# s1 and s2 from one product, a re-dealt start-up, and a new order of the first two row products in a graph attention kernel

### Which function is being tuned?

```python
h = jnp.maximum(_layernorm(x, axis=-1), 0.0)      # x: 8192 x 128, f32
def _L0_gnn_ref(x, adj, W, a):                    # called with h; adj: 8192 x 8192, int32
    h = x @ W                                     # W: 128 x 128
    s1 = h @ a1
    s2 = h @ a2
    e = leaky_relu(s1[:, None] + s2[None, :], 0.2)
    scores = jnp.where(adj > 0, e, NEG_INF)
    attention = jax.nn.softmax(scores, axis=1)
    return jax.nn.elu(attention @ h)
x = x + _L0_gnn_ref(h, adj, W, a)
```

### What was edited?

s1 and s2 come from one product (16 columns of the stationary operand for each), turned by one transpose for a quarter; the product that repeats s2 on all partitions for the rows is now one of its own, and the four s1 products with their four sets of transposes go. For that, rows of adj, x and out are dealt to partitions in another order, and each transfer of x and out in the finish becomes four of 32 partitions. Statistics of the next quarter of x are put between dependent small operations of VectorE. GpSimd normalises odd groups, ScalarE even ones; VectorE evacuates nine groups (five before). VectorE makes three low parts (six before), GpSimd the rest. Two edge operations are cut in two halves with other work between. In the first pair's second half, parity 1 starts after four groups of parity 0 and follows with two groups to one.

```diff
-    x_tiles = x.rearrange("(n l m r) f -> n m l r f", l=4, m=32, r=2)
+    x_tiles = x.rearrange("(n h l e o r) f -> n h o e l r f", h=2, l=4, e=8, o=2, r=2)
     x_quarters = x.rearrange("(g i p m) f -> g p i m f", g=NQ, p=P, m=GP)
-    out_tiles = out.rearrange("(n l m r) f -> n m l r f", l=4, m=32, r=2)
-    adj_view = adj.rearrange("(n l s e r) (g c) -> g r s n e l c", l=4, s=NS, e=8, r=2, g=NQ)
+    out_tiles = out.rearrange("(n h l e o r) f -> n h o e l r f", h=2, l=4, e=8, o=2, r=2)
+    adj_view = adj.rearrange("(n h l e o r) (g c) -> g r h o n e l c", h=2, l=4, e=8, o=2, r=2, g=NQ)
...
-        s2_ps = [acc_plus[0], acc_minus[0]]
-        s1_ps = [acc_plus[1], acc_plus[1], acc_minus[1], acc_plus[1]]
+        s_ps = [acc_plus[0], acc_minus[0]]
+        s2row_ps = acc_plus[1]
...
-        POOL_GROUPS = (2, 3, 6, 7, 10, 11, 14, 15)
-        DVE_EVACS = (9, 10, 11, 13, 15)
-        LOW_DVE = (0, 9, 11, 13, 14, 15)
+        POOL_GROUPS = (1, 3, 5, 7, 9, 11, 13, 15)
+        DVE_EVACS = (4, 8, 9, 10, 11, 12, 13, 14, 15)
+        LOW_DVE = (0, 14, 15)
...
+        def load_xres(eng, n):
+            for s in range(NS):
+                eng.dma_start(xres[32 * s:32 * s + 32, :, :], x_tiles[n, s // 2, s % 2, :, :, :, :])\
+                    .then_inc(xres_landed, 16)
+        def store_result(eng, n):
+            for s in range(NS):
+                eng.dma_start(out_tiles[n, s // 2, s % 2, :, :, :, :], result[32 * s:32 * s + 32, :, :])\
+                    .then_inc(result_stored, 16)
...
+            for g in range(NQ):
+                load_x(sp, 1, (g,), x_followed[g])
...
             def s2_rows(i):
-                act.wait_ge(s2_turned_parts, i + 1)
-                act.activation(s2row[:, 512 * i:512 * (i + 1)].rearrange("p (m b k) -> p m k b", k=NK, b=32),
-                               s2_ps[i % 2][:, :].rearrange("p (m k b) -> p m k b", k=NK, b=32),
+                act.wait_ge(s2row_mm, i + 1)
+                act.activation(s2row[:, 512 * i:512 * (i + 1)].rearrange("p (m b k) -> p m b k", k=NK, b=32),
+                               s2row_ps[:, :].rearrange("p (m k b) -> p m b k", k=NK, b=32),
                                ACT.Copy).then_inc(s2_copied, 1)
...
             normalise(0)
-            normalise(1)
+            normalise(2)
             spread_wa()
-            root(1)
             evacuate(0)
             evacuate(1)
+            root(1)
+            evacuate(2)
+            evacuate(3)
             normalise(4)
-            evacuate(2)
-            normalise(5)
-            evacuate(3)
+            normalise(6)
             root(2)
-            evacuate(4)
+            evacuate(5)
+            s2_rows(0)
+            evacuate(6)
             normalise(8)
-            evacuate(5)
-            evacuate(6)
-            normalise(9)
+            evacuate(7)
             root(3)
-            evacuate(7)
-            evacuate(8)
-            normalise(12)
-            normalise(13)
-            s2_rows(0)
-            evacuate(12)
             act.wait_ge(weights_step, 3)
             act.activation(small[:, 3:4], small[:, 2:3], ACT.Sqrt, scale=float(F)).then_inc(bound_root, 1)
+            normalise(10)
+            normalise(12)
+            normalise(14)
             act.wait_ge(minus_one, 1)
             act.activation(small[:, 11:12], small[:, 7:8], ACT.Exp)
...
-            s2_rows(2)
             act.wait_ge(bscaled_ready, 1)
             act.activation(bexp[:, :, :], bexp[:, :, :], ACT.Copy, scale=FP16_TOP).then_inc(bexp_ready, 1)
-            s2_rows(3)
+            den_highs(0)
             high_parts(0)
-            den_highs(0)
+            s2_rows(2)
             signs(0, 1, (0,))
             high_parts(1)
             signs(0, 1, (1,))
             high_parts(2)
+            s2_rows(3)
...
+            taken = [0] * (XP + 1)
+            def statistics(i, count):
+                for k in range(taken[i], min(taken[i] + count, NQ * GP) if i < XP else 0):
+                    g, m = k // GP, k % GP
+                    if i < 2 and m == 0:
+                        dve.wait_ge((x_started, x_followed)[i][g], 16)
+                    elif i >= 2 and k == 0:
+                        dve.wait_ge(x_landed[i], 16 * NQ)
+                    dve.bn_stats(stats[:, NQ * (GP * i + m) + g, :], x_sb[:, i, g, m, :]).then_inc(stats_taken, 1)
+                    taken[i] = k + 1
+            def after(ins, ahead, count=1):
                 step[0] += 1
                 ins.then_inc(stats_step, 1)
+                statistics(ahead, count)
                 dve.wait_ge(stats_step, step[0])
             def variances(i):
                 part = slice(i * NB // XP, (i + 1) * NB // XP)
...
+                ahead = i + 1 if i else XP
+                statistics(i, NQ * GP)
+                statistics(ahead, 1)
+                dve.wait_ge(stats_taken, NQ * GP * (i + 1))
...
-                after(dve.tensor_tensor(ln[:, 0, part], mean_e, mean_o, ALU.add))
+                after(dve.tensor_tensor(ln[:, 0, part], mean_e, mean_o, ALU.add), ahead, 0)
                 after(dve.scalar_tensor_tensor(ln[:, 6, part], ln[:, 4, part], 0.25, ln[:, 4, part],
-                                                 ALU.mult, ALU.mult))
+                                                 ALU.mult, ALU.mult), ahead)
                 dve.scalar_tensor_tensor(ln[:, 1, part], ln[:, 5, part], 1.0 / F, ln[:, 6, part],
                                          ALU.mult, ALU.add).then_inc(var_ready, 1)
+                statistics(ahead, 3)
             def inverse_roots(i):
                 part = slice(i * NB // XP, (i + 1) * NB // XP)
+                ahead = i + 1 if i else XP
                 dve.wait_ge(root_ready, i + 1)
...
+            def s_turn(i):
+                dve.wait_ge(s_mm, i + 1)
+                dve.transpose(s_turned[:, 16 * i:16 * (i + 1), :],
+                              s_ps[i % 2][:, :].rearrange("p (j b) -> p j b", b=32))\
+                    .then_inc(s_turned_parts, 1)
...
             variances(0)
             inverse_roots(0)
             weights()
-            for i in range(1, XP):
-                variances(i)
-                inverse_roots(i)
+            variances(1)
+            inverse_roots(1)
+            weights_largest()
+            variances(2)
+            evacuate((4,))
+            inverse_roots(2)
+            variances(3)
+            evacuate((8,))
+            inverse_roots(3)
+            s_turn(0)
             evacuate((9,))
+            first_edges(0, 2, 0)
             evacuate((10,))
-            s2_turn(0)
             evacuate((11,))
-            s1_turn(0)
-            weights_largest()
+            s_turn(1)
+            evacuate((12,))
             evacuate((13,))
-            s2_turn(1)
+            bound()
+            s1_copy((0,))
+            evacuate((14,))
             evacuate((15,))
-            s1_copy((0,))
-            bound()
-            s2_turn(2)
+            first_edges(0, 2, 1)
+            s_turn(2)
+            s_turn(3)
+            s2_largest()
             column_means()
-            s2_turn(3)
-            s2_largest()
-            first_edges(0)
             s2_shifts()
             def scaled_factors(gr):
                 dve.wait_ge(high_ready, 2 * gr + 2)
                 low_part(dve, gr, 1).then_inc(low_dve, 1)
-            codes(0, 0)
             dve.wait_ge(bscaled_ready, 1)
             scaled_factors(0)
+            codes(0, 0)
             masks(0, 0, first=True)
-            s1_turn(1)
+            s1_copy((1, 2, 3))
             low(0)
             scaled_factors(1)
-            s1_turn(2)
             scaled_factors(2)
             first_edges(1)
-            s1_turn(3)
             scaled_factors(3)
-            codes(0, 1)
-            s1_copy((1, 2, 3))
-            scaled_factors(4)
-            scaled_factors(5)
             dve.wait_ge(mean_mm, 1)
             dve.tensor_copy(mean_h[:, :], mean_ps).then_inc(mean_step, 1)
+            codes(0, 1)
+            scaled_factors(4)
             masks(0, 1, first=True)
+            scaled_factors(5)
             scaled_factors(6)
             first_edges(2)
             scaled_factors(7)
             masks(0, 2)
             first_edges(3)
             scaled_factors(10)
-            low(9)
             scaled_factors(11)
             scaled_factors(12)
-            low(11)
             codes(0, 3)
             scaled_factors(13)
             masks(0, 3)
             scaled_factors(14)
-            low(13)
             scaled_factors(15)
             low(14)
+            edges(1, 0, (0,))
             low(15)
-            edges(1, 0)
+            edges(1, 0, (1,))
             codes(1, 0)
             masks(1, 0)
...
+            def s_along(i):
                 wait_evacuated(pe, GP * i + GP - 1)
+                pe.wait_ge(wa_ready, 2)
                 if i >= 2:
+                    pe.wait_ge(s_turned_parts, i - 1)
                 for g in range(NQ):
```

(177 more changed lines are left out.)

39 lines of the change are left out of this document (15 added, 24 removed).

### What did one profiled run look like?

One profiled execution on the slowest core, in us unless ns is written; L12 is line 12 of the kernel. 1 busy time (PEld: TensorE's weight loads), 2 busy tenths in 40 slices (PEclk: granted clock), 3 DMA queues, 4 the chain that ended last, 5 costly groups with the idle time before them and its releaser, 6 DMA issues.

```text
span 981.0 us, 24297 instructions
## 1 busy us (share of the span) xinstructions
PE 948.7 (97%) x8473; PEld 832.5 (85%) x8597; DVE 870.5 (89%) x1184; ACT 640.3 (65%) x813; POOL 718.9 (73%) x1042
## 2 busy tenths in 40 slices
PE   4889899999999999999999999999999999999997
PEld 3467788888888888888888888888888888888886
DVE  7899988988998898889889988898899888988893
ACT  5987666776666667766666677666666766666670
POOL 5395888768777986877789768777886877778800
PEclk9999999999999999999999999999999999999999
DMA  7445998879888987988898879888977988898820
GB/s 255 181 185 216 353 346 301 292 270 350 296 303 304 341 296 287 332 305 290 309 344 297 294 252 365 300 297 315 342 291 279 317 326 290 298 335 309 303 94 16
DMA packets 92606, 281.44 MB, mean 287 GB/s; under 512 B 48432, under 2 KB 56752, under 8 KB 60848
## 3 DMA queue, kind: packets, MB, share of 16 engines
q0 software_dynamic: 76800, 251.84, 70.4%
q1 hardware_dynamic: 15792, 29.44, 8.2%
HBM read 276.89 MB, written 4.19 MB: 287 GB/s over the span
## 4 chain that ended last, share of the span: by engine, by line
PE 89%; DVE 3%; ACT 3%; POOL 2%; issue 1%; DMA 1%; SPq 0%; DVEq 0%; ACTq 0%
PE acc_plus L1074 45%; PE acc_minus L1075 45%; POOL uv L337 2%; ACT hn L473 1%; DMA uv<-in_x_dram 1%; DVE hn L895 0%; ACT uv L558 0%; DVE edge L772 0%; ACT code L429 0%; ACT uv L480 0%; DVE plus L792 0%; DVE uv L663 0%; SPq L279 0%; DVE code L782 0%; DVE uv L337 0%
## 5 line engine op out<-in xcount | busy, mean ns | idle before, releaser
L1074 PE MATMUL acc_plus<-uv,plus 128*128 128x258 f16 x4096 | 903.5, 273 | 9.6 <-POOL uv L337 6.2
L1075 PE MATMUL acc_minus<-uv,minus 128*128 128x258 f16 x4096 | 903.6, 273 | 0.0
L273 POOL DMA_DIRECT2D raw<-in_adj_dram x960 | 662.3, 710 | 178.7 <-DVE edge L772 134.4
L429 ACT ACTIVATE code<-s2row,s_now 128x1024 int8<-128x1024 f32 x480 | 508.6, 1137 | 63.9 <-DVE plus L792 62.9
L1074 PEld LDWEIGHTS acc_plus<-uv,plus 128*128 128x128 fp8e4 x4096 | 400.9, 98 | 58.2 <-POOL uv L337 8.7
L1075 PEld LDWEIGHTS acc_minus<-uv,minus 128*128 128x128 fp8e4 x4096 | 401.2, 98 | 48.4
L772 DVE TENSOR_SCALAR edge<-raw 128x4096 uint8<-128x4096 int32 x124 | 278.6, 2288 | 9.3 <-issue 9.2
L792 DVE STREAM_TRANSPOSE plus<-code 128x1024 uint32<-128x1024 uint32 x128 | 159.4, 1245 | 56.9 <-PE acc_minus L1075 52.0
L782 DVE SCALAR_TENSOR_TENSOR code<-code,edge 128x1024 uint32<-128x1024 uint32 x128 | 157.2, 1228 | 8.0
L459 ACT ACTIVATE hn<-hn 128x256 f32<-128x256 f32 x32 | 13.4, 417 | 206.9 <-DVE hn L836 206.9
L797 DVE TENSOR_SCALAR minus<-plus 128x1024 uint32<-128x1024 uint32 x128 | 90.4, 706 | 4.4
(11 more groups left out here) (117 smaller groups left out, 286.6 us busy)
## 6 DMA issues: line engine op xcount, KB each, us to landing
raw<-in_adj_dram POOLq DMA_DIRECT2D x960, 256.0 KB, 4.6
raw<-in_adj_dram SPq DMA_DIRECT2D x64, 128.0 KB
raw<-in_adj_dram SPq DMA_DIRECT2D x32, 256.0 KB
uv<-in_x_dram SPq DMA_DIRECT2D x16, 256.0 KB, 5.1
hn<-in_x_dram SPq DMA_DIRECT2D x32, 128.0 KB, 4.0
out_dram<-hn SPq DMA_DIRECT2D x32, 128.0 KB, 4.5
w_sb<-in_L_gnn_W_dram SPq DMA_DIRECT2D x1, 64.0 KB, 3.5
a_sb<-in_L_gnn_a_dram SPq DMA_DIRECT2D x2, 0.5 KB, 3.3
```

The source lines that it names most:

```text
L273: eng.dma_start(raw_rows[q][32 * g:32 * g + 32, s, :], adj_view[g, q // 2, 2 * (q % 2) + s, n, :, :, :]).then_inc(landed, 16)
L429: act.activation(code[:, slot, s * CC:(s + 1) * CC], s2row[:, h * CC:(h + 1) * CC], ACT.Sign, bias=bias).then_inc(signs_ready, 1)
L1074: pe.matmul(acc_plus[par][:, 0:2 * R], plus8[slot][:, gr % NT, k, :], uv[:, j, 0:2 * R], **ends)
L1075: ins = pe.matmul(acc_minus[par][:, 0:2 * R], minus8[slot][:, gr % NT, k, :], uv[:, j, UW:UW + 2 * R], **ends)
```

### How fast was the old version?

| | before |
|---|---|
| time, median of 3 | 983.16 us |
| profiled execution: time / span | 982.67 us / 981.0 us |
| busy: TensorE matmul, VectorE, ScalarE, GpSimd | 948.7, 870.5, 640.3, 718.9 us |
| share of the chain that ended last: PE, DVE, ACT, POOL | 89%, 3%, 3%, 2% |
| 20 to 40 us: PE, DVE, ACT, POOL busy | 18.08, 16.55, 18.90, 7.02 us |
| 60 to 100 us: PE, DVE, ACT, POOL busy | 34.17, 38.66, 31.29, 29.82 us |

### What happened to the run time?

The edit hardly moved the run time (+0.28%).

| | before | after |
|---|---|---|
| time, median of 18 runs each | 982.67 us | 985.83 us |
| ratio, 95% interval | | 1.0028 [1.0022, 1.0034] |
| span of the profiled execution | 981.0 us | 984.3 us |
| factors: scaled by the bound at | 41.22 us | 39.08 us |
| first product of the loop over pairs at | 100.95 us | 102.29 us |

The kernel is slower. The two spans differ by 3.3 us, and the table splits them without a remainder: the loop over row pairs starts 1.34 us later, it lasts equally long (877.07 us from its first product to the last result in both), and the end behind the last result is 1.96 us longer.

The account below looks back on a forecast made before the run. Ahead of TensorE's untouched loop, ScalarE was taken to set the pace until the factors, then VectorE and GpSimd: 983.2 - 4 - 3.5 + 1.5 + 0.3 = about 977.5 us, range 973.5 to 981.5.

Parts of the forecast that it names:

- The split transfers cost perhaps 0.3 us at the end: At the kernel's end: splitting the transfers of x and out was to add about 0.3 us.
- From the factors to the loop: ... 3.5 us less: Between factors and pair loop: VectorE loses three s1 turns and three low parts, gains a code operation; 3.5 us less.
- 1.5 us given back by GpSimd: Between factors and loop: GpSimd gets three more low parts, partly absorbed by 3.49 us idle; 1.5 us lost.
- I estimate the factors 4 us earlier: Start-up until the factors: ScalarE loses four evacuations, 2.3 us, and 1.50 us behind an edge operation goes; with gaps 4 us.
- the time changes by how much earlier that loop starts: Row-pair loop from 100.95 us: TensorE's own and untouched, so an earlier start shortens the time, plus the end's split transfers.
- The way to a slower kernel that I named: GpSimd's three low parts all beside edge operations, 9.2 us against 3.49 idle, earlier start lost: about 989 us; slower 0.07.

### Why was the prediction wrong?

I forecast 977.5 us, 973.5 to 981.5, and 985.83 was measured. In the forecast the column factors came 4 us earlier, the stretch from them to the loop over row pairs got 2 us shorter, and the end 0.3 us longer. In the traces the factors came 2.1 us earlier, the stretch got 3.5 us longer, and the end 1.96 us longer. The stretch is the step that failed, and the end is a term of far too small a size.

The main cause of the measured loss is in two pieces that the traces separate: of 3.3 us, 1.96 us is the end, where four stores of 32 partitions are issued in a row (2.83 us) in place of one (0.58 us), and 1.34 us is a later start of the loop. With the transfers split in the old kernel alone it took 984.75 us against 982.94, and its last result came when it came before. The later start has its own cause: TensorE's product that spreads the last quarter of s2 for the rows (the row product) was queued behind products that wait for slow low parts (the small fp16 remainders of the scaled copies of h, which GpSimd makes), and VectorE stood idle for 5.79 us in consequence. With that product moved ahead and nothing else, the idle time was 0.56 us and the loop began at 98.01 us instead of 102.29; 0.9 of these 4.3 us are factors that came earlier in that execution.

- "The split transfers cost perhaps 0.3 us at the end": a cost at the end was rightly seen, and its size was off by a factor of six. I took a transfer's cost to be its bytes. What counts behind the last result is the issues, 0.7 us each, one after the other on one queue.
- "From the factors to the loop: ... 3.5 us less", less 1.5 us given back by GpSimd: this step failed. I added and took away operations on VectorE and never asked what its next instruction would wait for. The stretch went from 59.7 to 63.2 us. It isn't shorter even without the fault: with the row product early it was 59.8 us, with the low parts returned to VectorE as well 59.6. So nothing was left of the 2 us net that I gave this step; where they went is told below the list.
- "I estimate the factors 4 us earlier": they came 2.1 us earlier in the profile of the change, and 3.0 to 3.9 us earlier in the five other traces with the same work up to there, so that over 1 us of this lies in the execution that was traced. The size was near. But moving the edge operation away that stood between the largest s2 and its use was no gain: it only stood elsewhere in the chain, as 1.27 and 1.14 us.
- "the time changes by how much earlier that loop starts": this was wrong too, and hidden by the idle time. The loop lasts 877.1 us in the four kernels where it starts at 100.95 us or later, but 878.2 to 882.7 us in the four where it starts at 97.3 to 98.0. With the row product early the loop began 4.3 us sooner than in the change, and the kernel took 985.05 us, no better against the kernel before. VectorE waited 4.85 us for loads of row pair 1, because an earlier end of the start-up also starts GpSimd's loads for pair 2 earlier (90.30 instead of 95.62 us), and the two streams share the transfer engines. Holding GpSimd's loads back until pair 1 had landed brought 981.58 us, 1.1 us under the old kernel and barely clear of noise, with the loop from 97.31 us.
- The way to a slower kernel that I named, GpSimd loaded with three more low parts, wasn't the one. With them back on VectorE the kernel took 986.36 us; and once GpSimd's loads were held back, it made no difference where they were (981.58 and 981.64 us).

Where the 3.5 us of the stretch went. These are, for the kernel before and for the one with the row product early, the stretch, its length, the busy time of PE, its weight loads, DVE, ACT and POOL, the granted clock, the busy share of the transfer engines and GB/s, and then VectorE's waits before it writes masks (us in total, times, longest), in the same order:

```profile
41.22:100.95 59.73, 49.67 (x395) 39.18 (x395) 57.17 (x74) 46.51 (x71) 44.65 (x36) 0.97 0.53 202
38.19:98.01 59.82, 50.65 (x390) 42.30 (x388) 55.36 (x59) 42.96 (x68) 54.95 (x42) 0.89 0.54 206
```
```profile
DVE plus L792 <- PE acc_minus L1075: 1.0, 1, 1.0
DVE plus L810 <- PE acc_minus L1094: 3.2, 2, 2.2
```

VectorE's work fell by 1.8 us and not by 3.5, as its edge operations, more of which now stand beside low parts of GpSimd, took 14.2 us in sum instead of 12.7. And its idle time grew by 1.9 us, most of it waits until TensorE is done with the masks that the new ones overwrite; TensorE in turn waited 7.7 us in the stretch for low parts of GpSimd instead of 6.2. TensorE's lower clock doesn't set the length: in the kernel with the row product early, the three low parts back on VectorE and GpSimd's loads held back it was 1.00, and the stretch took 59.6 us all the same.

The loads of pair 1 are late because they run slowly from 20 us on. Busy time of each engine in stretches of the change as it was (stretch, its length, PE, its weight loads, DVE, ACT, POOL, granted clock, mean busy share of the transfer engines, GB/s):

```profile
10.00:20.00 10.00, 7.59 (x40) 4.81 (x40) 8.80 (x51) 8.36 (x27) 6.00 (x15) 0.85 0.79 304
20.00:30.00 10.00, 7.51 (x49) 4.65 (x48) 9.05 (x35) 8.58 (x25) 6.54 (x14) 0.81 0.51 202
...
80.00:90.00 10.00, 6.99 (x55) 5.73 (x55) 9.96 (x14) 9.98 (x15) 9.68 (x9) 0.93 0.51 213
```

While x is loaded over 128 partitions, the engines are 0.79 busy; with SP's adjacency loads of 32 partitions they are half busy (0.49 to 0.51) at 176 to 213 GB/s, though SP goes on issuing them until 84.8 us. SP's issuing isn't what holds them up: even with GpSimd's loads held back, the last load landed 21.57 us after its issue. The Trainium skill, page "DMA: Bandwidth & Descriptors", section "Why a DMA increments its semaphore by 16 and not by 1", says that a transfer runs on as many engines, up to 16, as divide the slowest dimension of both of its patterns, and from SP always on the lowest-numbered ones; the slowest dimension of these loads, as the program writes them, is 8. By that, half of the engines never take part in them, and the trace agrees with its share of 0.51. No run here changed the shape of these loads, so that it is the reason was not shown.

Of the sharing, the same page of the Trainium skill says in "SWDGE vs HWDGE vs iDMA" that the loads of GpSimd and those of SP feed different queues inside each transfer engine, and that the engine takes turns between them. The runs agree: pair 1's last load, issued by 79.5 us in both, took 21.57 us to land with GpSimd's loads held back and 30.82 us with them begun at 90.3 us.

Not settled: which single cause keeps the stretch from the factors to the loop at 59.6 to 59.8 us in all variants without the idle time. The longer edge operations and the waits are read from the traces; no run took one of them away alone.

### What carries over to other kernels?

An instruction that nothing waits for yet still needs a good place in an in-order queue: ask what stands ahead of it there, and what that waits for. Price an earlier start-up only up to the next supply it meets, here loads that another engine's earlier loads push back; and price work behind the last result by the number of its issues, since nothing hides it.

### What did the runs show of the hardware that was not expected?

- Holding loads back made the kernel faster: 985.05 to 981.58 us with 12.24 us of idle time put into GpSimd's queue.
- Four stores of 32 KB took 2.83 us to issue, one of 128 KB 0.58 us; the end of the kernel grew by 1.96 us.
- VectorE and GpSimd lengthen each other's operations: an edge operation of 2.29 us took 3.25 us beside low parts of GpSimd, and the low part 3.20 us in place of about 1.17. The rows look like turns: the edge operation, from 91.41 us, ended 2.15 us behind the low part that was running (90.90 to 92.51), and the next low part ended 1.01 us behind the edge operation. The Trainium skill, page "SBUF — State Buffer", section "Who interferes with whom", says that the two engines share a pair of ports, and that against a VectorE instruction in a mode that uses both of VectorE's port pairs, whichever issues first holds the shared pair for its whole instruction while the other is blocked. The rows fit that; that the edge operation runs in such a mode was not shown.
- TensorE waited 3.31 us for a low part and then went on. Its granted clock was 0.83 on average from 50 to 60 us, that is for part of it at 1.2 instead of 2.4 GHz, and the row product took 1.94 us where the one at 38.43 us took 1.06.
